# Two score banks and four chunk banks in layer 1, with fp32r projections and an early start of batch 0

## What was changed

In layer 1 the score banks are 0 and 1 instead of 0, 1 and 2, and the chunk banks are 2, 4, 5 and 6 instead of 4, 5 and 6. The square weights, the first feed-forward weight and the key and value weights of the cross attention are kept as whole quantization steps in fp32r, with the step size applied when the result is evacuated. The normed activations are split into a high and a low fp32r part, so that a product of two float32 matmuls becomes one of four fp32r matmuls; VectorE computes the low part in two instructions for each turn. The key and value projections in layer 0 lose the matmuls with the low part of the weight. Batch 0's first norm, turns, query and key projections are done during layer 0's last head and projections of its last batch, and batch 1's norms and the loads of the four residuals come later. The side work has new places, and the values of a cross unit are loaded into one buffer instead of two.

```diff
-SCORE_BANKS, VALUE_BANK, CHUNK_BANKS, SIDE_BANK = (0, 1, 2), 3, (4, 5, 6), 7
+SCORE_BANKS, VALUE_BANK, CHUNK_BANKS, SIDE_BANK = (0, 1), 3, (2, 4, 5, 6), 7
...
-SELF_AT = {1: -12, 2: 0, 3: 12}
-EARLY = {"a.t0": 0, "a.t1": 0, "a.q0": 1, "a.q1": 2, "a.k0": 3, "a.k1": 4, "a.v0": 6, "a.v1": 7}
-CROSS_AT = {0: 25, 1: 42, 2: 60, 3: 74}
+SELF_AT = {2: 3, 3: 16}
+EARLY = {"a.t0": 3, "a.t1": 4, "a.q0": 6, "a.q1": 7, "a.k0": 8, "a.k1": 9, "a.v0": 10, "a.v1": 11}
+CROSS_AT = {0: 30, 1: 46, 2: 62, 3: 78}
...
             def project(key, w, col):
 
                 o = begin_side(key)
-                wait_turned(key[0], key[1][0])
+                pe.wait_ge(s["x_lo"], TURN_INDEX[key[0], key[1][0] + ".t1"] + 1)
                 for k in range(2):
-                    mm = pe.matmul(bank(o), w[:, k, span(col, P)], xt1[:, k, :], start=(k == 0), stop=(k == 1))
+                    for part, x in enumerate((xhiA, xloA) if early(key) else (xhi, xlo)):
+                        mm = pe.matmul(bank(o), w(k, span(col, P)), x[:, k, :], start=(k + part == 0),
+                                       stop=(k + part == 2))
                 mm.then_inc(s["side_full"], 1)
...
+            def turned_low(key):
+
+                st, k, n = LN_OF[key[1][0]], int(key[1][3]), TURN_INDEX[key]
+                xt, hi, lo = (xt1A, xhiA, xloA) if early(key) else (xt1, xhi, xlo)
+                dve.wait_ge(s["x_hi"], n + 1)
+                if n:
+                    dve.wait_ge(s["x_lo"], n)
+                dve.tensor_scalar(xt[:], ps[:, SIDE_AT[key], :], lng[:, 2 * st, k:k + 1], lng[:, 2 * st + 1, k:k + 1],
+                                  ALU.mult, ALU.add).then_inc(side_free[SIDE_AT[key]], 1)
+                wait_side_free(dve, key)
+                dve.tensor_tensor(lo[:, k, :], xt[:], hi[:, k, :].bitcast(F32), ALU.subtract).then_inc(s["x_lo"], 1)
...
                     if kind == "v":
                         o, key = bank(KV_BANKS[pos % 4], D), span(P * n, P)
-                        pe.matmul(o, cA_hi[:, key], wvA_hi[:], start=True, stop=False)
-                        pe.matmul(o, cA_lo[:, key], wvA_hi[:], start=False, stop=False)
-                        pe.matmul(o, cA_hi[:, key], wvA_lo[:], start=False, stop=False)
-                        pe.matmul(o, cB2[:, key], wvB2[:], start=False, stop=False)
-                        pe.matmul(o, cB2[:, key], wvB_lo[:], start=False, stop=True).then_inc(s["v_mm"], 1)
+                        pe.matmul(o, cA_hi[:, key], wvA[:], start=True, stop=False)
+                        pe.matmul(o, cA_lo[:, key], wvA[:], start=False, stop=False)
+                        pe.matmul(o, cB2[:, key], wvB2[:], start=False, stop=True).then_inc(s["v_mm"], 1)
...
+                        if last and not following:
+                            for name in {6: ("a.t0", "a.t1"), 9: ("a.q0",)}.get(k, ()):
+                                side((0, name))
...
+                    if last and pos == V_FIRST + LOOP_TILES - 1:
+                        pe.wait_ge(s["rec_done"], NB * H0 + 1)
+                        side((0, "a.q1"))
+                        side((0, "a.k0"))
...
             pe.wait_ge(s["b_open"], 1)
-            for key in side_at(BEFORE):
-                side(key)
+            for name in ("a.v0", "a.v1"):
+                side((0, name))
...
             dve.wait_ge(s["b_open"], 1)
-            for part in range(NORM_PARTS + 1):
-                first_norm(0, part)
-            for part in range(NORM_PARTS):
-                norm(0, "a", part)
-            rest((0, "a.q0"))
...
-            for part in range(NORM_PARTS + 1):
-                first_norm(1, part)
-            for part in range(NORM_PARTS):
-                norm(1, "a", part)
             for n in range(chunks_of(0)):
                 chunk_maximum1(0, n)
```

More of the change, by code:

```diff
@@ L124 @@
 SPLITS = [key for key in SIDE if key[1][2] in "qkx"]
+TURNS = [key for key in SIDE if key[1][2] == "t"]
+TURN_INDEX = {key: n for n, key in enumerate(TURNS)}
 SPLIT_INDEX = {key: n for n, key in enumerate(SPLITS)}
@@ L129, with early, stage_use @@
 STG = 3
+NORM_AT = {}
+for b in range(1, NB):
+    for n in range(2 * NORM_PARTS + 1):
+        NORM_AT.setdefault(n // 3 if b == 1 else SELF_AT[b] + n, []).append((b, n))
+def early(key):
+    return key[0] == 0 and key[1][0] == "a"
+def stage_use(n):
+    return n // 2 + 1 if n < 4 else (n - 4) // STG + 1
 DEN_AT, REC_AT, MULT_AT = {}, {}, {}
@@ L281, in program, with flat, scale, stage @@
         st_stored = [sem(f"st_stored{i}") for i in range(STG)]
+        sa_stored = [sem(f"sa_stored{i}") for i in range(2)]
         qs_loaded = [sem(f"qs_loaded{i}") for i in range(QSLOTS)]
         block = ctx.enter_context(nc.Block())
[L285 to L289, removed]
+        def flat(w):
+            return w[:].rearrange("p k n -> p (k n)")
+        weights = [*(flat(raw) for raw, _ in squares), flat(ro[0]), flat(ro[1]),
+                   rk[:, 0, :], rk[0:DB, 1, :], rv[:, 0, :], rv[0:DB, 1, :], *(raw[:] for raw, _ in ff1), flat(w2)]
+        STEP = (0, 1, 2, 3, 4, 5, 6, 6, 8, 8, 15, 15, 15, 15, 14)
+        STEP_FF1 = 15
+        steps = {**{i: flat(w) for i, (_, w) in enumerate(squares)}, **{i: weights[i] for i in range(6, 10)},
+                 **{10 + i: w[:] for i, (_, w) in enumerate(ff1)}}
+        def scale(c):
+            return qd[:, 0, c:c + 1]
+        def stage(n):
+            return stgA[n % 2] if n < 4 else stg[(n - 4) % STG]
+        def stored(n):
+            return sa_stored[n % 2] if n < 4 else st_stored[(n - 4) % STG]
+        def remainder(n):
+            return xt1A if n < 4 else sr[n % 2]
+        def score_scale(key):
+            return fold[:, 0:1] if key[1][0] == "a" else fold[:, 1:2]
         def span(s0, n):
@@ L384, in _, with store_stack @@
             load_a(1)
-            def layer0_batch(b, first, last):
+            def store_stack(key):
+                b, name = key
+                n, i = SPLIT_INDEX[key], int(name[3])
+                dst = {"q": stack_q, "k": stack_k, "x": stack_x}[name[2]][b, 2 * i:2 * i + 2]
+                sp.wait_ge(s["lo_done"], n + 1)
+                for r0, rn, s0, sn in KRUNS if name[2] == "k" else QRUNS:
+                    for r in range(rn):
+                        sp.dma_start(dst[:, :, r0 + r].rearrange("g h d n -> (g h) d n"), stage(n)[:, s0 + r % sn, :]) \
+                          .then_inc(stored(n), 16)
+            def layer0_batch(b, first, last):
+                if last:
+                    sp.wait_ge(s["ctx_hi"], 3 * NB)
+                    sp.wait_ge(s["ctx_lo"], 2 * NB)
+                    sp.wait_ge(s["ctx_mask"], NB)
+                    sp.wait_ge(s["keys_ready"], 3 * NB)
+                    sp.wait_ge(s["xr_stored"], 16 + 16)
+                    sp.dma_start(xr0[:], residual[0]).then_inc(s["xr_back0"], 16)
                 for h in range(2, H0):
@@ L429, in store_values @@
                     sp.dma_start(vdst[:, span(k0, kn), :], vst[:, span(k0, kn), :]).then_inc(s["vx_stored"], 16)
+                if last:
+                    sp.wait_ge(s["norm_ready"], 1)
+                    sp.dma_start(residual[0], xr0[:]).then_inc(s["xr0_stored"], 16)
+                    store_stack((0, "a.q0"))
                 store_values(0, V_FIRST)
@@ L439, in layer0_batch @@
                             sp.dma_start(dst[:, r0 + r], stk[i][:, s0 + r % sn, :]).then_inc(s[stored], 16)
+                if last:
+                    store_stack((0, "a.q1"))
                 store_values(V_FIRST, KT - V_FIRST)
+                if last:
+                    store_stack((0, "a.k0"))
+                    store_stack((0, "a.k1"))
                 sp.wait_ge(s["xr_ready"], b + 1 + 1)
@@ L460, in _ @@
             sp.sem_inc(s["b_open"], 1)
[L463 to L475, removed]
             def stacks_stored(b, names):
@@ L502, in load_values @@
                     return
[L503 to L507, removed]
+                sp.dma_start(vc[:], values_x[batch_of(u)][:, :, span(G * DH1 * (u % NG), G * DH1)]) \
+                  .then_inc(s["vc_loaded"], 16)
             load_queries(0)
@@ L511, in _ @@
             load_key_heads(1, range(G))
+            sp.wait_ge(s["xr0_stored"], 16)
+            for b in range(NB):
+                sp.dma_start(xres[b][:], residual[b]).then_inc(s[f"xr_back{b}"], 16)
             load_queries(2)
             load_key_heads(2, range(2))
-            sp.dma_start(w1[:].rearrange("p k n -> p (k n)"), parked[:, 0:4 * FF]).then_inc(s["w_back"], 16)
-            sp.dma_start(w2[:].rearrange("p k n -> p (k n)"), parked[:, 4 * FF:6 * FF]).then_inc(s["w_back"], 16)
+            wait_side_free(sp, (0, "a.v1"))
+            for i, (_, w) in enumerate(ff1):
+                sp.dma_start(w[:].bitcast(F32), parked[i]).then_inc(s["w_back"], 16)
+            sp.dma_start(flat(w2), parked2).then_inc(s["w_back"], 16)
             load_values(NS)
@@ L544, in _ @@
                     now = first_place(u) + k
+                    for key in SPLITS:
```

(211 more changed lines are left out.)

564 lines of the change are left out of this document (219 added, 345 removed).

## What the kernel has to compute

```python
def layer0(x, ctx):                    # x 4x512x256, ctx 4x1601x192, 8 heads of 256
    Q, K, V = heads(x @ Wq), heads(ctx @ Wk), heads(ctx @ Wv)
    attn = softmax(Q @ K.T / sqrt(256))
    return layernorm(merge(attn @ V) @ Wo + x) * gamma + beta

def linear(x, w, b=None):              # 8-bit quantization of the weight, one step for the tensor
    y = x @ fake_quant_w(w).T
    return y if b is None else y + b

def layer1(x, ctx):                    # 16 heads of 16
    x = cross_attn(layernorm(x, ln1), layernorm(x, ln1), q1, k1, v1, o1) + x   # self: 512 keys
    x = cross_attn(layernorm(x, ln2), ctx, q2, k2, v2, o2) + x                 # cross: 1601 keys
    hidden, gate = split(linear(layernorm(x, ln3), ff1, ff1_b))                # 256 -> 2 x 1024
    return linear(hidden * gelu(gate), ff2, ff2_b) + x
```

## The kernel as it stood

| | before |
|---|---|
| median of three runs | 2961.36 us |
| the profiled execution: time, span | 2964.2 us, 2962.4 us |
| TensorE busy, instructions | 2708.0 us (91%), 12260 |
| VectorE busy | 2073.6 us (70%) |
| ScalarE busy | 1286.6 us (43%) |
| mean granted clock of TensorE | 0.953 |

### Its profile

The page is one execution under the profiler, slowest core; times in us unless marked ns, Lnnn a source line. Parts: engine busy times, 40 slices in busy tenths (PEclk is TensorE's granted clock), DMA queues, the critical chain, the costliest instruction groups (busy, mean ns, idle before and its releaser), DMA issues.

```text
span 2962.4 us, 36484 instructions
## 1 busy us (share of the span) xinstructions
PE 2708.0 (91%) x12260; PEld 1639.9 (55%) x12260; DVE 2073.6 (70%) x3779; ACT 1286.6 (43%) x2304; POOL 339.4 (11%) x208
## 2 busy tenths in 40 slices
PE   3798998999989999999998488889999999999898
PEld 3576877887778777777777223323323233233225
DVE  3799876788768887678883676777777567566532
ACT  0132333333333333333333156663576656656661
POOL 2799001000020000100000100011001000000000
PEclk7799999999999999999999599998999999999999
DMA  8000403001020010200003424332233113113100
GB/s 260 7 15 4 143 12 115 4 7 40 11 99 20 7 40 11 93 26 7 4 1 108 142 78 113 108 105 56 60 78 79 32 32 86 32 32 78 24 14 17
DMA packets 126586, 162.97 MB, mean 55 GB/s; under 512 B 39880, under 2 KB 101068, under 8 KB 124624
## 3 DMA queue, kind: packets, MB, share of 16 engines
q1 hardware_dynamic: 125936, 160.64, 19.0%
q0 software_dynamic: 512, 0.53, 0.1%
HBM read 104.51 MB, written 60.56 MB: 56 GB/s over the span
## 4 chain that ended last, share of the span: by engine, by line
PE 78%; DVE 13%; issue 3%; ACT 2%; SPq 2%; DMA 2%; DVEq 0%; POOL 0%; ACTq 0%; POOLq 0%
PE ps L1080 9%; PE ps L1054 7%; PE ps L1096 7%; PE ps L969 5%; PE ps L852 3%; DVE nmp L1631 3%; PE ps L853 3%; PE ps L854 3%; PE ps L837 3%; PE ps L856 3%; PE ps L855 3%; PE ps L841 3%; PE ps L838 3%; PE ps L839 3%; PE ps L840 3%; PE ps L806 3%
## 5 line engine op out<-in xcount | busy, mean ns | idle before, releaser
L1283 ACT ACTIVATE pe<-ps 128x512 f32<-128x512 f32 x1088 | 583.0, 601 | 315.0 <-PE ps L1096 312.5
L1631 DVE TENSOR_REDUCE nmp<-ps 128x1 f32<-128x401 f32 x1024 | 510.6, 567 | 266.0 <-PE ps L1054 265.6
L1156 ACT ACTIVATE pt<-ps 128x512 f32<-128x512 f32 x416 | 248.7, 598 | 883.3 <-PE ps L841 823.7
L1054 PE MATMUL ps<-ks,qs 96*128 96x401 bf16 (+1 forms) x1280 | 425.3, 362 | 60.2 <-DMA ks<-stack_k 18.3
L1096 PE MATMUL ps<-qs,ks 104*128 104x512 bf16 x1088 | 410.8, 391 | 39.3 <-ACT pe L1283 37.5
L1441 DVE TENSOR_TENSOR acc<-acc,pt 128x512 f32<-128x512 f32 x384 | 276.1, 719 | 203.1 <-ACT ph L1157 195.8
L1054 PEld LDWEIGHTS ps<-ks,qs 96*128 96x128 bf16 x1280 | 126.1, 99 | 363.2 <-DVE nmp L1631 198.2
L1443 DVE TENSOR_TENSOR pl<-pt,ph 128x512 fp32r<-128x512 f32 x416 | 301.5, 725 | 0.0
L1383 DVE TENSOR_REDUCE nmp<-ps 128x1 f32<-128x402 f32 x512 | 271.7, 569 | 26.7 <-PE ps L782 26.3
L1096 PEld LDWEIGHTS ps<-qs,ks 104*128 104x128 bf16 x1088 | 105.0, 98 | 267.7 <-ACT pe L1283 165.7
L1157 ACT ACTIVATE ph<-ps 128x512 fp32r<-128x512 f32 x416 | 246.7, 593 | 0.0
(11 more groups left out here) (223 smaller groups left out, 4109.7 us busy)
## 6 DMA issues: line engine op xcount, KB each, us to landing
ks<-stack_kx SPq DMA_DIRECT2D x64, 364.0 KB, 5.6
stack_kx<-stk SPq DMA_DIRECT2D x48, 416.0 KB
abuf<-scr_a SPq DMA_DIRECT2D x32, 256.0 KB, 2.7
rB<-rden_d SPq DMA_DIRECT2D x32, 256.0 KB, 4.6
ks<-stack_k SPq DMA_DIRECT2D x64, 112.0 KB, 3.7
vc<-values_x SPq DMA_DIRECT2D x16, 416.0 KB, 9.8
stack_q<-stg SPq DMA_DIRECT2D x48, 128.0 KB
stack_k<-stg SPq DMA_DIRECT2D x48, 128.0 KB
```

The lines of the kernel that those rows point to most:

```text
L1054: pe.matmul(bank(CHUNK_BANKS[slot % CHUNK_DEPTH], kn), qs[0:MROW, u % QSLOTS, i, span(P * q, P)], ks[0:MROW, key_slot(u, i), span(k0, kn)] ...
L1283: sc.activation(pe1[:, n % 8, :], ps[:, SCORE_BANKS[n % SCORE_DEPTH], :], ACT.Exp, scale=DH1 ** -0.5) \
L1631: dve.tensor_reduce(dst, ps[:, o, 0:m], AX.X, ALU.max, negate=True).then_inc(s["c_free"], 1)
```

## Timing with the edit

The kernel now needs 1.2% more time.

The changed kernel takes 2997.3 us (median; 2994.16 to 2999.36), against 2962.14 us for the kernel before on the same chip: 1.0117 times as long, with a 95% interval of 1.01 to 1.0135. The forecast was 2890 us.

What follows compares the result with a forecast made beforehand. Three stretches were said to matter: the passage between layers, layer 1's side work between tiles, and the tail. Terms -40+17-38-19-9+25+8-10 gave -66 us; likeliest time 2890 us, range 2830 to 2940.

Steps and rivals of the forecast that it cites:

- The passage between the layers: Layer 0 to layer 1: a serial chain from the last residual at 1626.0 us to the first chunk maxima ending at 1690.7 us.
- batch 0's and batch 1's work that left the passage: Between layers 0 and 1: batch 0's part done inside layer 0 and batch 1's norms moved later, 40 us off.
- the smaller projections in layer 0: Layer 0: two of five matmuls go from 21 tiles in each of four batches, counted as 9 us off.
- work moved into layer 0: Layer 0: work added to its last head and last key and value projections, 8 us put back.
- The forecast's price for layer 0: Layer 0 key and value projections: each matmul that goes was priced at 0.18 us.
- The 9 us for batch 1's norms: Layer 1's self units: batch 1's norms now stand among them, 9 us put back.
- The cheaper projections: Layer 1: four fp32r matmuls save 0.8 us per projection; 38 us counted between tiles, 19 us in the tail.
- the tail: End of the kernel: 24 cheaper projections, all in line, 19 us off.
- VectorE's steps: Turns of the normed activations: two more VectorE steps in each turn, 8 us added.
- The two score banks: Layer 1's attention tiles: two score banks for three make TensorE wait more for exponentials, 25 us added.
- a fourth chunk bank: Layer 1's chunk maxima: a fourth chunk bank takes 10 us off.
- The forecast's strongest way to a slower kernel: Layer 1: two banks make 272 tiles each wait 0.5 us, 136 us instead of 25, giving 3001 us; slower 0.07.

## Afterwards

### Why the prediction was wrong

The forecast was 2890 us, 71 us less than before (its sum of -66 us gives 2895 us); the change took 35 us more than the kernel before. The main cause is a part of the change that the forecast had no term for, the order of work in SyncE's queue. The change moved the loads of keys and queries for the unit after next (`load_key_heads(u + 2, ...)`, `load_queries(u + 2)`) from the first to the fourth tile of a unit (`if k == 3`), and moved the stores of the bf16 stacks ahead of the loads of their tile; the description of the change leaves both out. With these loads put back at the first tile the changed kernel took 2950.8 us instead of 2997.3; with the stores put behind them as well it took 2920.0 us. So the load order costs 77 us, and without it the change is 43 us faster than the kernel before (2963.4 us on that chip). From the other side, the move to the fourth tile alone, made in the kernel before, cost 40.7 us.

- **How it costs.** A self unit has only four tiles and lasts some 20 us (302.3 us for 15 of them before). A load at its first tile is ahead of its use by a whole unit, one at the fourth tile by a single tile. The stacks stored during the unit now stand ahead of the load, six issues of 0.57 us each, and each stack waits until VectorE has finished its low part; the loads behind it wait too, though most of them need nothing of it. In one such place VectorE ends a low part at 1775.43 us, the stores begin at 1775.45 us, the load of the queries goes out at 1780.18 us, and TensorE, idle for 5.68 us, starts at 1784.90 us. In units 0 to 14 such waits were 0 us before, 70.6 us after, 39.5 us with the loads back at the first tile, and 11.8 us with the stores behind them; the units took 302.3, 385.6, 343.9 and 318.2 us. Two more waits of the changed kernel, 11.6 us, stand where the first cross units are prepared, and go with the stores behind the loads. That the wait sits in the queue, and not at the DMA engines, is also how the Trainium skill has it ("DMA: Bandwidth & Descriptors", section "Anatomy of one DMA — SWDGE (gpsimd) path"): in its account of transfers issued by GpSimd it notes that DMA engines do not wait on semaphores, and that such a wait is made by the issuing sequencer. The trace agrees for SyncE: the stores begin 0.02 us after the low part ends, and the load at 1779.21 us goes out 0.1 us after the stores' 3.66 us of issues.
- **The granted clock adds to it.** Behind a load wait of 5.68 us the matmuls stood 0.43 us apart instead of 0.23 us, and the granted clock was 0.50 where it had been 1.00 ahead of the wait, the lower of the clock's two levels (1.2 and 2.4 GHz). Over units 0 to 14 the granted clock was 0.84 after the change, 0.95 before and 0.91 with most of the waits taken away. Behind that wait a projection in four fp32r matmuls took 4 x 0.43 = 1.7 us, as much as the float32 projection took before at the full clock. The Trainium skill describes the same pattern ("TensorE: Matmul & The Clock Gate", section "HAM oscillation — how this bites in real kernels"): a DMA wait between groups of matmuls throttles TensorE, so that the next group starts at the low rate. The trace agrees, in the spacing after the wait.
- **The passage between the layers was forecast rightly as a sum, but not in its parts.** The sum was 41 us up to the first scores: 40 us for batch 0's and batch 1's work that left the passage, 9 us for the smaller projections in layer 0, and 8 us back for work moved into layer 0. The first exponential comes 39.6 us earlier. But the last residual of layer 0, which by the 8 and the 9 us should have landed 1 us earlier, landed 10.4 us later, and from there to the end of the first chunk maxima it took 14.7 us instead of 64.7, 50 us less where the forecast had 40. That the two errors cancel is luck. A part of the 10.4 us is SyncE's queue again: the residual's store went out 3.7 us after VectorE had the residual ready, behind stack stores; in the kernel before it went out 0.1 us after. The forecast's price for layer 0, 0.18 us for each matmul that goes, is that of the key tiles; those of the 13 value tiles in each batch followed each other at 0.12 us. The 9 us for batch 1's norms belong to the self units. With the loads in order these units are still 15.9 us longer than before in units 0 to 14, with 11.8 us of load waits and 26.9 us more of VectorE work in them (237.6 against 210.7 us).
- **The cheaper projections brought less than was counted, as far as the runs show it.** The forecast counted 38 us between the tiles and 19 us in the tail. With 9 us for batch 1's norms and 8 us for VectorE's steps against them, the 32 units were to gain 21 us apart from the banks. With loads ahead of the stores and three score banks they took 1176.9 us against 1181.9, a gain of 5 us: the cross units gained 19.4 us (812.7 against 832.1 us) and the self units lost 14.4 us, with 11.2 us of load waits still in them. What the projections alone brought there was not measured. The tail gained 11.7 us: in it TensorE's busy time falls by 16 us (from 78.9 to 62.8 us), but 5 us of new waits come in, 3.7 us of them for the low part of the last turn, which the projections now need.
- **The two score banks cost about what was forecast.** The net of two score banks and a fourth chunk bank was put at 15 us (25 less 10). In the kernel before it cost 12.7 us (the cross units 20.9 us longer, the self units 8.0 us shorter), in the kernel with its loads in order 10.0 us, and in the changed kernel, where the loads hold up the tiles anyway, 6 us. The forecast's strongest way to a slower kernel, 0.5 us on each of 272 tiles by the banks, did not happen: the time came out on that side, and near its 3001 us, for another reason.

With the loads in order and two score banks, the change stands 43.4 us below the kernel before, against the 66 us of the sum. In the profiled executions of the two kernels the first exponential then comes 37.4 us earlier (41 us in the sum), the units take 2.2 us more (6 us less in the sum) and the tail 11.0 us less (19 us in the sum). How the 15.9 us that stay in the self units split between the load waits that are left, batch 1's norms and the low parts was not measured.

### What to carry to other kernels

Read a diff's DMA issues as a queue of their own: for each load, how many tiles lie between its issue and its first use, and which semaphore waits stand ahead of it on the issuing engine. A store that waits for a late result delays each prefetch behind it, so put the prefetches that are ready first. Move a load later only where the unit is long and not where it is short: with the loads at the fourth tile alone, the sixteen units of 4 tiles took 33.8 us more and the sixteen of 13 tiles 3.5 us more. A sum of engine times can be near in most of its terms and still miss the result when one queue was left out.

### What the runs showed of the hardware that was not expected

Cheaper matmuls can lose their gain right behind a wait: four fp32r matmuls at 0.43 us each took the 1.7 us that the float32 form takes at the full clock (1.72 us), because the granted clock was 0.50 behind the 5.68 us wait. They are still the cheaper form there: at the passage of the kernel before, with a granted clock of 0.55 from 1648 to 1655 us, two float32 projections took 6.76 us, 3.4 us each:

```profile
1648.12 6.76 PE ps L969 x8
```

And the SyncE queue issues unevenly: a stack store takes 0.57 us per issue in the self units (median of the changed kernel), but stores to the cross key stacks at the end of a layer-0 batch have a median of 1.44 us and up to 2.43 us, and in the kernel before a median of 1.49 us and up to 2.03 us. The early stores of batch 0 stand among those of the last batch, with medians of 1.01 us (queries) and 0.66 us (keys) and up to 2.16 us, and the last residual of layer 0 started 13 us later than before (1631.81 against 1618.54 us). What makes the issues there slower was not tried.
